# One quarter of the output product moved ahead of k's product on TensorE

### What is the reference?

```python
h = (x - mu) * jax.lax.rsqrt(var + LN_EPS)
h = h * (1.0 + scale[:, None, :]) + shift[:, None, :]
q = (h @ Wq.T)                      # 16 heads of 64
c_kv = h @ Wkd.T                    # latent, 256 wide
k, v = c_kv @ Wku.T, c_kv @ Wvu.T   # 4 heads of 64 each
q = q * cos + _rotate_half(q) * sin
k = k * cos + _rotate_half(k) * sin
attn = jax.nn.softmax(q @ k.T / 8, axis=-1)
out = (attn @ v) @ Wo.T
return x + out
```

### Which lines change?

In each slot TensorE issues the last quarter of the output product (row i-3, second column half, second half of the contraction) right after the first score block of row i-1, ahead of k's product of row i. It stood behind the second score block. Nothing else differs: no other engine's order, no semaphore, no data.

```diff
                 out_product(i - 3, 1, 0)
                 pv_product(i - 2, 0, parity)
                 scores(i - 1, 0)
+                out_product(i - 3, 1, 1)
                 kv_product(i)
                 scores(i - 1, 1)
-                out_product(i - 3, 1, 1)
                 q_product(i, 1)
                 scores(i - 1, 2)
                 pv_product(i - 2, 1, parity)
```

### Where does the old version spend its time?

How to read it: one execution, slowest core, us unless ns; L and a number is a source line. 1 busy time by engine, 2 the same in 40 slices (tenths; PEclk the granted TensorE clock), 3 DMA queues, 4 the chain that set the end, 5 groups by cost and what they waited for, 6 DMA issues and landing times.

```text
span 2079.1 us, 33841 instructions
## 1 busy us (share of the span) xinstructions
PE 2000.3 (96%) x9672; PEld 1568.9 (75%) x9672; DVE 1426.7 (69%) x2466; ACT 1353.3 (65%) x3597; POOL 1121.7 (54%) x905
## 2 busy tenths in 40 slices
PE   5779999999999999999999999999999999999997
PEld 3557777777777777777777777777877777777775
DVE  5767667667767767767767767767767766776663
ACT  2656666676676676676676676666666666667653
POOL 0545555555555555555555555555555555555552
PEclk9889999999999999999999999999999999999999
DMA  9335455455455445445445445545545545445433
GB/s 378 114 94 132 116 133 132 117 132 132 118 130 134 118 128 136 120 124 140 119 120 139 126 116 138 132 115 134 137 116 131 134 116 134 131 117 132 123 97 97
DMA packets 308322, 271.79 MB, mean 131 GB/s; under 512 B 107856, under 2 KB 271824, under 8 KB 307280
## 3 DMA queue, kind: packets, MB, share of 16 engines
q1 hardware_dynamic: 308304, 271.58, 48.6%
HBM read 86.37 MB, written 34.08 MB: 58 GB/s over the span
## 4 chain that ended last, share of the span: by engine, by line
PE 58%; ACT 12%; POOL 8%; DMA 5%; SPq 5%; issue 4%; DVE 3%; POOLq 0%; ACTq 0%; DVEq 0%
PE bank_b L393 16%; PE bank_g L393 11%; PE bank_h L393 10%; ACT qt L614 10%; PE bank_c L393 8%; POOL qt L1083 8%; PE bank_pair L463 5%; DMA q_raw<-qsq 5%; SPq L246 5%; PE bank_a L393 4%; PE bank_h L475 3%; DVE pa L841 2%; ACT pa L567 2%; PE bank_g L475 1%; DVE wo L902 0%
## 5 line engine op out<-in xcount | busy, mean ns | idle before, releaser
L1083 POOL TENSOR_TENSOR qt<-q_raw,qt 64x512 fp32r<-64x512 f32 x256 | 413.7, 1616 | 79.8 <-ACT qt L614 64.9
L393 PE MATMUL bank_g<-wo,yt 128*128 128x512 f32 x1536 | 381.8, 398 | 10.2 <-DVE wo L902 8.1
L393 PEld LDWEIGHTS bank_g<-wo,yt 128*128 128x128 f32 x1536 | 284.8, 189 | 121.2 <-issue 50.3
L393 PE MATMUL bank_h<-wo,yt 128*128 128x512 f32 x1536 | 373.6, 392 | 0.0
L393 PE MATMUL bank_b<-wq,ht 128*128 128x512 f32 x1536 | 362.2, 391 | 0.0
L393 PE MATMUL bank_a<-wq,ht 128*128 128x512 f32 x1536 | 361.4, 390 | 0.0
L614 ACT ACTIVATE qt<-q_raw 64x512 fp32r<-64x512 f32 x256 | 288.6, 1127 | 84.4 <-DMA q_raw<-qsq 82.9
L393 PEld LDWEIGHTS bank_b<-wq,ht 128*128 128x128 f32 x1536 | 289.4, 188 | 61.4
L393 PEld LDWEIGHTS bank_h<-wo,yt 128*128 128x128 f32 x1536 | 284.9, 188 | 59.2 <-issue 0.8
L393 PEld LDWEIGHTS bank_a<-wq,ht 128*128 128x128 f32 x1536 | 284.3, 188 | 56.3
L625 ACT ACTIVATE pa<-pa,neg_max 128x128 f32<-128x128 f32 x512 | 199.6, 391 | 187.1 <-DVE neg_max L846 187.0
(11 more groups left out here) (83 smaller groups left out, 2819.9 us busy)
## 6 DMA issues: line engine op xcount, KB each, us to landing
xs<-in_x SPq DMA_DIRECT2D x64, 512.0 KB, 3.8
xt<-xsq SPq DMA_DIRECT2D x256, 128.0 KB, 2.7
q_raw<-qsq SPq DMA_DIRECT2D x512, 64.0 KB, 2.1
pa<-psq SPq DMA_DIRECT2D x256, 128.0 KB, 2.9
pb<-psq SPq DMA_DIRECT2D x256, 128.0 KB, 2.6
res<-in_x SPq DMA_DIRECT2D x64, 512.0 KB, 4.0
out_y<-res SPq DMA_DIRECT2D x128, 256.0 KB, 2.2
ada_w<-in_w_ada SPq DMA_DIRECT2D x8, 1024.0 KB, 12.2
```

What stands on the lines that cost most here:

```text
L393: mm = pe.matmul(bank_ap, stationary(s, k), moving(m, k), start=(k == n_k[0] and (s, m) == PASSES[0]), stop=(k == n_k[1] and (s, m) == PAS ...
L1083: pool.tensor_tensor(qt[others, n, :, side, :], q_raw[rows, :, :].rearrange("p t j -> p j t"), qt[rows, n, :, side, :].bitcast(F32), ALU.s ...
```

### What were the times without the change?

| | before |
|---|---|
| time, median of 3 | 2081.61 us (2081.39 to 2081.98) |
| the profiled execution's own time | 2080.87 us |
| its span | 2079.1 us |
| TensorE matmul busy | 2000.3 us (96%) |
| VectorE busy | 1426.7 us (69%) |
| ScalarE busy | 1353.3 us (65%) |
| GpSimd busy | 1121.7 us (54%) |
| granted TensorE clock, mean | 0.989 |

### What was predicted before the run?

TensorE, nearly gapless, was taken to set the row of about 31 us. The late h costs 0.44 to 0.5 us a row, recovered wait included; about 61 rows make 27 to 31 us: 2109 us, range 2094 to 2122.

### Faster or slower?

New time over old: 1.0207, so slower.

| | before | after |
|---|---|---|
| time, median | 2081.70 us (2081.39 to 2081.98) | 2125.24 us (2122.51 to 2125.95) |
| span of the profiled execution | 2079.1 us | 2123.5 us |
| TensorE matmul busy | 2000.3 us | 1994.9 us |

The ratio is 1.0207, 95% interval 1.0189 to 1.0224: the change makes the kernel 2.1% slower, 43.5 us, or 0.70 us in each of about 62 rows. The steady rows, from one turn of k to the next between 300 and 1900 us of the traces, are 30.96 us long before and 31.64 us after in the mean.

The account below looks back on a forecast made before the run.

Parts of the forecast that it names:

- k's product 2.75 us later: On TensorE, the moved quarter ahead of k's product makes it end at about 1024.34 instead of 1021.59.
- the turn of k and VectorE's order behind it later with it: On in-order VectorE, the turn starts 2.80 us later; maxima, exponentials and second score add shift too, the cast 1.40 us.
- the step from that shift to TensorE's first wait: TensorE would wait in front of the next slot's output and latent products, 0.44 to 0.5 us a row.
- h's chain: VectorE's cast of h, then GpSimd's subtraction, ends at 1035.49, overrunning the latent product's 0.96 us slack by 0.44 us.
- the refilled wait: TensorE's 0.28 us idle before the second score block, filled by the moved quarter, gives back 0.2 to 0.3 us a row.
- the prediction's opposite case: VectorE's chain closes up by 0.5 us or more, only recovered waits remain: about 2069 us; faster given 0.11.

### Why was the prediction right in direction and too small?

**Main cause.** The change is slower because TensorE's second product of probabilities and v now waits, in each of 62 rows, for VectorE's second residual add to free its PSUM bank: 1.05 us in the records, 1.11 us from start to start. The add is late because VectorE, in its fixed order, first waits 2.46 us for k's product, which comes 2.75 us later now that the moved quarter stands ahead of it, and only then does the maxima that release ScalarE's exponentials and the next score add. With the same late k's product but the turn of k placed behind those maxima, the kernel took 2055.7 us instead of 2125.2 us, and TensorE had no wait left in its steady rows. The chip's queues bear this out: VectorE did no later piece of its order while it waited. The Trainium skill, page "PSUM — Partial Sum Buffer", section "Engine vs sequencer instructions", calls the queues of ScalarE, VectorE and GpSimd strict FIFO; the trace agrees.

**Right: k's product 2.75 us later, and the turn of k and VectorE's order behind it later with it.** From the start of the first score block, k's product came 2.74 us later and the turn 2.73 us. The prediction said 2.80 us for the turn, as it put 0.1 us between the product's end and the turn; the trace has 0.04 us. The prediction followed the shift through ScalarE back to VectorE, with 3.60 us from the turn to the second score add; the trace has 3.61 us. From the turn of k to the end of GpSimd's subtraction, which gives the low part of h, it reckoned 11.05 us; the trace has 11.00 us.

**Wrong: the step from that shift to TensorE's first wait.** The prediction followed VectorE's order to the cast of h, found the latent product, which needs h, held up by 0.44 to 0.5 us a row, and let TensorE wait there. It passed over the residual add on the way, which TensorE needs earlier: for the product that stands right behind the third score block, ahead of the output and latent products. In the kernel before, that add ended at 1028.92 us and the product started at 1031.18 us, a slack of 2.26 us; the shift of 2.80 us overruns it by 0.54 us, where h's chain was overrun by 0.44 us. With the shift as it was (2.73 us) and the 0.14 us from the end of the add to the start of the product (1049.26 to 1049.40), that is 0.61 us. The moved quarter also fills the wait that TensorE had ahead of the second score block, which brings TensorE to this product another 0.5 us earlier. So the whole wait stood ahead of the product of probabilities and v, and none before the output and latent products, where the prediction put it. That the add sets the row, and not the cast, was shown by doing the cast first: h was ready 0.50 us sooner after the turn of k, the add 1.37 us later, and the rows grew by 1.37 us where TensorE's clock stayed up (33.0 us) and by more where it did not. The kernel took 2289.2 us.

**How much that step was worth.** Less than it seems. With the residual add done 2.4 us earlier behind the turn of k, and y's low part and the cast left where they were in VectorE's order, the waits moved to y's low part and to the low part of h. The kernel still took 2122.3 us, and its steady rows were 31.64 us long, as with the change. The chain that the prediction named was real, then, and the direction was not luck. In that run the cast also overlapped an add of GpSimd and took 0.86 us instead of 0.68. Less those 0.17 us a row the chain to h alone gives, as an estimate, 2112 us, near the predicted 2109; the other 13 us up to 2125.2 would be the add that was passed over. No run took the overlap away by itself, so this split is not shown.

**Mis-sized: the refilled wait.** The prediction put the wait ahead of the second score block, which the moved quarter fills, at 0.2 to 0.3 us a row, as the records have it (0.28 us in the row shown, 0.23 us in the mean of the steady rows). It was worth 0.44 us: the changed order with the turn of k out of the way took 27 us less than the kernel before, while the kernel before with that same order of VectorE took 2081.5 us, the same as ever, and the steady rows are 30.52 and 30.96 us long. A start-to-start reading shows why: with the wait, k's product and the score block behind it took 2.37 us of TensorE's time (1020.04 to 1022.41 us), without it 1.85 us, 0.52 us less in this row. The record of 0.28 us is the idle time alone. The score block is also longer behind a wait (0.71 against 0.63 us), and without one it starts 0.17 us before the recorded end of the product ahead of it. The error did not enter the predicted time, since that was reckoned against the old start of the latent product; it made the prediction's opposite case, in which only the filled wait counts and the kernel gets faster, too modest at 2069 us: with nothing late on VectorE the kernel took 2055.7 us.

**The sum as measured.** 62 x 1.11 us lost ahead of the product of probabilities and v, less 27 us regained, is 42 us; measured 43.5 us.

### What carries over to other kernels?

When a product is delayed, list every piece of the in-order engine behind its consumer, with the slack of each reader before and after, and take the smallest slack, above all of the pieces that free a bank: the first reader to be overrun sets the row, and those behind it may stand only 0.1 to 0.2 us away. Moving the consumer of the late product behind work that others wait for can cost nothing in the old order and be worth everything in the new one (2081.5 us against 2081.5, but 2055.7 against 2125.2). Size a wait of TensorE by starts with and without it, not by its recorded idle time.

### What did the runs show of the hardware?

- The cast of h (128x1024, float32 to float32r, SBUF to SBUF) does not share time with GpSimd's add of q. Alone it takes 0.68 us. Overlapped, it ended 0.55 to 0.56 us after that add ended, wherever it had started: the add ended at 1050.99, 1032.85, 1022.23 and 1047.23 us in four kernels, the cast at 1051.55, 1033.40, 1022.78 and 1047.79 us, with lengths of 0.86, 0.86, 1.45 and 0.78 us. The fourth is the kernel of 2055.7 us, in which TensorE did not wait for h. The Trainium skill, page "SBUF — State Buffer", section "Who interferes with whom", says that casts can enter a mode that uses the port pair shared with GpSimd, and that whoever issues first holds it for the whole instruction; these rows agree. No run took the overlap away by itself.
- With the cast of h done ahead of the residual add TensorE waited 2.42 us in each row. In one such row 5.5 us at a mean granted clock of 0.69 followed, between the levels of 1.2 and 2.4 GHz, and the matmuls there took 1.6 us longer; in another, from 1816.5 us on, the granted clock behind the same wait was 1.00 and the matmuls took no longer. With waits of 1.05 us a row the granted clock stayed at 1.00 from 400 to 1950 us. Over the span of the slowest kernel, slower matmuls (81.5 us) cost as much as the longer waits (81.8 us).
